# First attention's last head between the quarters of an output pair, and two tiles' residuals in the next part

### What is the reference?

```python
x = x + _L0_attn_ref(_layernorm(x), ...)   # 32 heads of 128
x = x + _L0_ffn_ref(_layernorm(x), ...)    # low-rank additions on w1, w3, w2
...
# in _L0_attn_ref, after the blockwise linear attention of all heads:
xf = attn.astype(jnp.float32)
xf = xf * jax.lax.rsqrt(jnp.mean(xf * xf, axis=-1, keepdims=True) + EPS)
normed = norm_w * xf.astype(attn.dtype)
gate = jax.nn.sigmoid(hidden_states @ gate_w.T)
return gate * normed @ out_w.T
```

### Which lines change?

The last step of the first attention becomes a function of its own on VectorE and TensorE. The quarters of the pair ahead (heads 28 and 29) stand between the last head's turned keys, scores, update and attention, and the fourth quarter stands behind the sum of squares. The last two heads get tiles of their own for high and low parts; ScalarE makes their high parts, and squares and gates the last head in halves. GpSimd adds the last squares after the last low part, ahead of the weight splits. The last output pair is made with both heads at once, in four quarters. The residuals of tiles 6 and 7, with the addition of their products, move into the feed-forward part, among its statistics; for that, the PSUM banks and some tiles are shared by both parts. The second read of the input is split into two loads. The functions keys, decay_scores, turn_keys and output_part are the bodies of the former step, score and output_pair under names of their own.

```diff
         wv_h, wv_l = sb("wv_h", [P, KT, D], F32R), sb("wv_l", [P, KT, D], F32R)
+        late = ExitStack()
+        with late:
+            def over(name, shape, dt=F32R):
+                return late.enter_context(nc.sbuf_tensor(f"a0_{name}", shape, dt))
+            g30 = [over("g30_h", [P, T]), over("g30_l", [P, T])]
+            over("under_more", [P, WP + T - 2 * T], F32)
+            g31 = [over("g31_h", [P, T]), over("g31_l", [P, T])]
...
+        LAST_O = [[w_h[:, i * D:(i + 1) * D], w_l[:, i * D:(i + 1) * D]] for i in range(2)]
+        LAST_UNITS = [TU, UNIT[0], UNIT[0], TU]
 
...
             sp.wait_ge(s("attn_done"), H0)
-            sp.dma_start(x_again[:, :, :], x_dram.rearrange("(t p) d -> p t d", p=P)).then_inc(s("x_again_in"), 16)
+            for i, (t0, t1) in enumerate(((0, 2), (2, NT))):
+                sp.dma_start(x_again[:, t0:t1, :], x_dram[t0 * P:t1 * P, :].rearrange("(t p) d -> p t d", p=P)
+                             ).then_inc(s(f"x_again_in{i}"), 16)
...
             for i in range(2):
-                split_o(NG - 1, 2 + i, 4 * NG - 2)
+                pool.wait_ge(s(f"raw_s_in{i}"), 16 * (4 * NG - 2 + i))
+                pool.wait_ge(s("p4"), 6 * NG - 1)
+                both(*LAST_O[i], raw_s[:, i, :], s("o_ready"), s("o_hi"), H0 - 2 + i)
             clear(nc, s0)
             f0_split_la(nc, pool, s2, top)
             pool.wait_ge(s2("lb_in"), 16)
             f0_split_lb(nc, pool, s2, top, 0)
-            for w in (1, 3):
-                pool.wait_ge(s2(f"w{w}_merged"), 1)
-                f0_split_w(nc, pool, s2, top, w, 0)
-            pool.wait_ge(s("squared"), H0)
+            pool.wait_ge(s("last_squared"), 2)
+            pool.wait_ge(s("last_g_ready"), 2)
             pool.wait_ge(s("sq_added"), H0 - 1)
             nc.gpsimd.tensor_tensor(sq_sum[:, :], sq_sum[:, :], sq, ALU.add).then_inc(s("sq_added"), 1)
+            pool.wait_ge(s2("w1_merged"), 1)
+            f0_split_w(nc, pool, s2, top, 1, 0)
             pool.wait_ge(s("ms_ready"), 1)
             nc.gpsimd.tensor_tensor(rms[:, :], ms[:, :], top["neg_half"][:, 0:NT], ALU.pow
                                     ).then_inc(s("rms_ready"), 1)
+            pool.wait_ge(s2("w3_merged"), 1)
+            f0_split_w(nc, pool, s2, top, 3, 0)
             for t in F0_EARLY:
                 ln_gpsimd(nc, pool, s2, b2, F0_EARLY, t)
 
...
                 step(NG - 1, j, False, True)
-            square(H0)
+            act.wait_ge(s("gated"), H0 - 1)
+            nc.scalar.activation(LAST_G[0][0], TH[2][:, :], ACT.Identity, scale=nw_half[:, H0 - 2:H0 - 1]
+                                 ).then_inc(s("g_hi"), 1)
+            for half in (1, 0):
+                act.wait_ge(s("attn_done"), H0)
+                if half == 0:
+                    act.wait_ge(s("last_gated"), 1)
+                nc.scalar.activation(halves(sq)[half], halves(SC)[half], ACT.Square).then_inc(s("last_squared"), 1)
+            for half in range(2):
+                act.wait_ge(s("last_gated"), half + 1)
+                nc.scalar.activation(halves(LAST_G[1][0])[half], halves(TH[3])[half], ACT.Identity,
+                                     scale=nw_half[:, H0 - 1:H0]).then_inc(s("last_g_hi"), 1)
             ln_scalar(nc, act, s2, b2, F0_EARLY)
 
...
+            def last_step():
+
+                g, j, n = NG - 1, G4 - 1, H0 - 1
+                p = qk_pair(g, j, True)
+                sums(p, U1_QK, n - 1)
+                states(n, j - 1)
+                more_sums(p, n, kT[:, X2])
+                last_sums(p, n, U1_QK, qT[:, X1], qT[:, X2], kT[:, X1])
+                gate(n, j - 1, 2 * NG)
+                keys(n, j)
+                add_square(n)
+                decay(n, g, j)
+                decay_scores(n, j)
+                states(H0, j)
+                add_out(2 * g, 0)
+                dve.wait_ge(s("g_hi"), n)
+                nc.vector.scalar_tensor_tensor(out=LAST_G[0][1], in0=TH[2][:, :], scalar=nw_half[:, n - 1:n],
+                                               in1=LAST_G[0][0], op0=ALU.mult, op1=ALU.subtract
+                                               ).then_inc(s("g_ready"), 1)
+                add_out(2 * g, 1)
+                dve.wait_ge(s("th_ready"), 2 * NG + 1)
+                dve.wait_ge(s("attn_done"), H0)
+                for half in range(2):
+                    if half:
+                        dve.wait_ge(s("last_squared"), 1)
+                    to = halves(TH[3])[half]
+                    nc.vector.scalar_tensor_tensor(out=to, in0=to, scalar=1.0, in1=halves(SC)[half], op0=ALU.add,
+                                                   op1=ALU.mult).then_inc(s("last_gated"), 1)
+                for half in range(2):
+                    dve.wait_ge(s("last_g_hi"), half + 1)
+                    nc.vector.scalar_tensor_tensor(out=halves(LAST_G[1][1])[half], in0=halves(TH[3])[half],
+                                                   scalar=nw_half[:, H0 - 1:H0], in1=halves(LAST_G[1][0])[half],
+                                                   op0=ALU.mult, op1=ALU.subtract).then_inc(s("last_g_ready"), 1)
+                for w in (1, 3):
+                    dve.wait_ge(s2("lora_done"), 1)
+                    dve.wait_ge(s2(f"raw{w}_in"), 16)
+                    f0_merge(nc, top, UNIT[1], w).then_inc(s2(f"w{w}_merged"), 1)
+                add_out(2 * g, 2)
...
                 step(0, j, True, False)
             with dve.Fori(1, NG - 1) as g:
                 for j in range(G4):
                     step(g, j, False, False)
-            for j in range(G4):
+            for j in range(G4 - 1):
                 step(NG - 1, j, False, True)
-            states(H0, G4 - 1)
-            for w in (1, 3):
-                dve.wait_ge(s2("lora_done"), 1)
-                dve.wait_ge(s2(f"raw{w}_in"), 16)
-                f0_merge(nc, top, UNIT[1], w).then_inc(s2(f"w{w}_merged"), 1)
-            gate(H0, G4 - 1, 2 * NG + 1)
-            gate_high(H0, G4 - 1, None)
-            gate_low(H0, G4 - 1)
+            last_step()
+
+            def add_last(i):
+
+                dve.wait_ge(s("last_done"), i + 1)
+                a = acc[:, 2 * i:2 * i + 2, :].rearrange("p a b -> p (a b)")
+                nc.vector.tensor_tensor(a, a, LAST_UNITS[i], ALU.add).then_inc(s("last_added"), 1)
+
+            add_last(0)
             dve.wait_ge(s("sq_summed"), 1)
             nc.vector.tensor_scalar(ms[:, :], SC[:, 0:NT], 1.0 / (H0 * DH0), EPS, ALU.mult, ALU.add
                                     ).then_inc(s("ms_ready"), 1)
 
             def x_out(t):
                 if t % 2 == 0:
-                    add_out(2 * NG - 1, t // 2, (UNIT[0], UNIT[1], TU, UNIT[0]))
-                    dve.wait_ge(s("out_added"), 8 * NG - 3 + t // 2)
+                    if t:
+                        add_last(t // 2)
+                    dve.wait_ge(s("last_added"), t // 2 + 1)
                 if t == 0:
                     dve.wait_ge(s("rms_ready"), 1)
-                    dve.wait_ge(s("x_again_in"), 16)
+                dve.wait_ge(s(f"x_again_in{0 if t < 2 else 1}"), 16)
                 nc.vector.scalar_tensor_tensor(out=x[:, t, :], in0=acc[:, t, :], scalar=rms[:, t:t + 1],
                                                in1=x_again[:, t, :], op0=ALU.mult, op1=ALU.add).then_inc(s("x_out"), 1)
                 dve.wait_ge(s("x_out"), t + 1)
 
-            ln_vector(nc, dve, s2, b2, F0_EARLY, x_out, lambda t: x_out(t + 4))
+            def after_low(t):
+
+                if t == 0:
+                    add_out(2 * NG - 2, 3)
+                if t < 2:
+                    x_out(t + 4)
+
+            ln_vector(nc, dve, s2, b2, F0_EARLY, x_out, after_low)
+            dve.wait_ge(s("out_added"), 8 * NG - 4)
+            dve.wait_ge(s("last_done"), 4)
 
         @block.tensor
...
+            def last_out(i):
+
+                for c in range(2):
+                    t = 2 * i + c
+                    q = slice(t * P, (t + 1) * P)
+                    out = LAST_UNITS[i][:, c * BANK:(c + 1) * BANK]
+                    for h in range(2):
+                        last = mm3(nc, out, LAST_G[h][0][:, q], LAST_G[h][1][:, q], *LAST_O[h], h == 0, h == 1)
+                last.then_inc(s("last_done"), 1)
+
+            def last_step():
+                g, j, n = NG - 1, G4 - 1, H0 - 1
+                p = qk_pair(g, j, True)
+                free = after_pair(p + 1)
+                first_products(p, [(s("plain_half"), 2), (s("th_ready"), 2 * NG + 1), (s("c21"), p)], p + 2)
+                update(n, j - 1)
+                last_products(p, p + 2)
+                attend(n, j - 1)
+                turn_keys(n, False)
+                pe.wait_ge(s("g_ready"), H0 - 2)
+                pe.wait_ge(s("o_ready"), H0 - 2)
+                output_part(2 * g, 0, free)
+                score(n, False)
+                update(H0, j)
+                output_part(2 * g, 1, free)
+                attend(H0, j)
+                output_part(2 * g, 2, free)
```

(113 more changed lines are left out.)

### What does the profiler show before the change?

One profiled execution on the slowest core, in us unless ns is written; L12 is line 12 of the kernel. 1 busy time (PEld: TensorE's weight loads), 2 busy tenths in 40 slices (PEclk: granted clock), 3 DMA queues, 4 the chain that ended last, 5 costly groups with the idle time before them and its releaser, 6 DMA issues. The chain is left out here.

```text
span 1885.8 us, 27587 instructions
## 1 busy us (share of the span) xinstructions
PE 1819.5 (96%) x10133; PEld 1431.3 (76%) x10133; DVE 1143.1 (61%) x1909; ACT 479.8 (25%) x651; POOL 999.1 (53%) x1164
## 2 busy tenths in 40 slices
PE   7999999999999999999999879998989999999999
PEld 5888888888888888888888768887754444467887
DVE  7674774774874855747747665513667888636601
ACT  4221111211211211211112121102314676653200
POOL 6686756755854846747546446544731222245432
PEclk9999999999999999999999989999997999999999
DMA  3111111111111111111101022201033333011112
GB/s 102 48 58 52 45 43 47 39 42 47 45 50 36 45 42 46 52 34 47 42 26 51 21 81 87 82 30 52 23 65 59 55 60 58 11 34 51 51 45 73
DMA packets 51702, 93.22 MB, mean 49 GB/s; under 512 B 8928, under 2 KB 14592, under 8 KB 51232
## 3 DMA queue, kind: packets, MB, share of 16 engines
q1 hardware_dynamic: 50976, 90.77, 17.3%
q10 hardware_dynamic: 640, 1.31, 0.4%
HBM read 75.79 MB, written 2.10 MB: 41 GB/s over the span
## 5 line engine op out<-in xcount | busy, mean ns | idle before, releaser
L409 POOL TENSOR_TENSOR a_w_l<-a_raw,a_w_h 128x1024 fp32r<-128x1024 f32 x96 | 205.6, 2142 | 8.0
L763 DVE TENSOR_TENSOR x<-x,a_ps 128x1024 f32<-128x1024 f32 x64 | 77.9, 1218 | 166.8 <-PE a_ps L184 166.8
L1733 ACT ACTIVATE a_pr<-a_ps 128x1024 f32<-128x1024 f32 (+1 forms) x192 | 153.4, 813 | 74.8 <-PE a_ps L1953 57.7
L1669 POOL TENSOR_SCALAR_AFFINE_SELECT a_pr<-a_pr 128x256 f32<-128x256 f32 x128 | 52.0, 406 | 194.1 <-ACT a_pr L1733 193.4
L72 POOL TENSOR_TENSOR tick<-neg_half 128x1 f32<-128x1 f32 x120 | 35.0, 292 | 218.3 <-PE a_ps L184 210.9
L184 PE MATMUL a_ps<-a_tt_h,a_w_l 128*128 128x512 f32 x376 | 147.3, 392 | 0.0
L182 PE MATMUL a_ps<-a_tt_h,a_w_h 128*128 128x512 f32 x376 | 146.8, 390 | 0.0
L183 PE MATMUL a_ps<-a_tt_l,a_w_h 128*128 128x512 f32 x376 | 146.7, 390 | 0.0
L1973 PE MATMUL a_ps<-a_K,a_Q 64*128 64x512 f32 (+2 forms) x384 | 128.6, 428 | 7.8 <-DVE a_mx L1861 2.6
L182 PE MATMUL f_ps<-xh_h,f_w_h 128*128 128x512 f32 x304 | 120.3, 396 | 7.6 <-PEq L235 5.0
L182 PE MATMUL a_ps<-xh_h,a_w_h 128*128 128x512 f32 x290 | 120.4, 415 | 3.7 <-POOL a_w_l L409 2.9
(11 more groups left out here) (248 smaller groups left out, 4673.5 us busy)
## 6 DMA issues: line engine op xcount, KB each, us to landing
a_raw<-in_a_wpair SPq DMA_DIRECT2D x96, 256.0 KB, 2.6
f_raw<-in_f_w SPq DMA_DIRECT2D x54, 256.0 KB, 2.7
a_raw_s<-in_a_wout SPq DMA_DIRECT2D x32, 256.0 KB, 2.8
a_raw_s<-in_a_wv SPq DMA_DIRECT2D x28, 256.0 KB, 2.6
a_cst<-in_a_cst SPq DMA_DIRECT2D x32, 129.0 KB
a_Q<-a_q_h SPq DMA_DIRECT2D x64, 64.0 KB
f_raw<-in_f_w SPq DMA_DIRECT2D x11, 320.0 KB, 2.9
a_K<-a_k_h SPq DMA_DIRECT2D x54, 64.0 KB
```

The source lines that it names most:

```text
L409: nc.gpsimd.tensor_tensor(to_l, src, to_h, ALU.subtract).then_inc(done, 1)
L763: nc.vector.tensor_tensor(a, a, units[i], ALU.add).then_inc(s("out_added"), 1)
L1669: nc.gpsimd.affine_select(tri, tri, [[0, 2], [1, P]], ALU.is_ge, 0.0, base=0, channel_multiplier=-1).then_inc(s("selected"), 1)
L1733: nc.scalar.activation(pr[n % SLOTS][:, 2 * i:2 * i + 2, 0:width], S[at % 2][:, :, skip:skip + width], ACT.Exp, scale=0.25).then_inc(s("sc ...
```

### How long did it take before?

| | |
|---|---|
| median of 3 runs | 1894.01 us (1885.36 to 1902.45) |
| profiled execution | 1887.87 us, span 1885.8 us |
| busy, share of the span | TensorE 96%, VectorE 61%, GpSimd 53%, ScalarE 25% |
| mean granted TensorE clock | 0.982 |

### Did it help?

Run time went down by 0.58%.

The kernel after takes 1879.94 us (median of 12 runs, 1874.10 to 1884.40) against 1886.62 us for the kernel before beside it (12 runs, 1884.84 to 1902.45). The medians are 6.7 us apart and the means 10.2 us. The ratio estimated from all these runs is 0.9942 with a 95% interval of 0.9922 to 0.9962; 0.58% of 1886.62 us is 10.9 us, and the interval allows 7.2 to 14.7 us. Runs of one kernel spread by 10 us (after) and 18 us (before), and the mean granted clock with them (0.986 in the run of 1874.10 us, 0.979 in that of 1884.27 us), so the parts of the seam are compared in the traces, not by single times.

A forecast was written before the change was run, and what follows sets the result against it. TensorE was taken to bound the kernel (busy 96% of the span). The next part starting 9.5 us earlier and gaining 1.5 us sum to 11 us of 1894, 0.6%: predicted 1883 us, range 1872 to 1894.

The forecast's parts named there:

- Idle time of TensorE in the seam: From the last even output pair's first quarter to the next part's first products: about 13.2 us idle of 50.3, to be filled.
- Start of the next part: First products behind the last output pair: to begin about 41 us after that pair's first quarter starts, 9.5 us earlier.
- the 7 allowed: Before the next part: some 7 us for waiting on the reciprocal root, clipped last tiles and handing buffers over.
- Relief of VectorE: End of first attention: two high parts up to 1.66 us, a 1.21 us addition, two 0.75 us residuals removed, about 5.9 us.
- The next part: Behind its first products: pays 2.7 us on VectorE, regains up to 2.8 us of half clock; counted gain 1.5 us.
- The sum: Whole kernel: earlier start of the next part plus the gain within it, 11 us of 1894, 0.6%.
- The other side: Last head's chain outlasts its hiding products, TensorE idles 14 us, clock drops sooner: 1897 us; slower by over 1% had 0.03.

### Why the prediction held in time, and which of its terms did not

The main cause of the 10.9 us (ratio 0.9942, 0.9922 to 0.9962) is the order of the work at the end of the first attention, on TensorE above all. Output quarters of the pair ahead now stand in and behind the last head's chain instead of in front of it, so the last head's attention begins 13.5 us behind the first product of head 30's attention (the mark) instead of 24.8 us. The tail from that attention to the next part stays about as long (29.7 against 28.8 us), since TensorE, idle for 9.8 us of it before, took up the moved quarters there and is idle for 5.0 us now.

Two experiments show it. With the relief of VectorE put back (VectorE makes the high parts, all residuals stand in the first attention) and the order kept, the stretch from the mark to the next part's low-rank product took 58.0 us, against 65.2 before and 54.2 after: 7.2 of the 10.95 us that the full change gained in the traces stayed, and the kernel took 1881.72 us (ratio 0.9942, 0.9920 to 0.9965). With the quarters put back ahead of the turned keys and TensorE kept at work by products that nothing reads, 8.0 us of the gain were lost, of which up to 1.2 us may be those products' own, and the ratio was 0.9985 (0.9964 to 1.0007). There the clock was 1.00 up to the sum of squares, and attention and sum each came 8.3 us later.

Those 8.3 us are the quarters' part of the 11.3 us by which the attention moved. The other 3.0 us are VectorE's order: in the kernel before, head 30's high and low parts, 1.51 us each, stood on VectorE ahead of the last head's keys:

```profile
1069.78 1.51 DVE L748 TENSOR_SCALAR a_g_h<-a_th,a_nw_half 128x1024 fp32r<-128x1024 f32 x1
...
1071.32 1.51 DVE L754 SCALAR_TENSOR_TENSOR a_g_l<-a_th,a_nw_half,a_g_h 128x1024 fp32r<-128x1024 f32 x1
...
1072.76 1.27 DVE L811 TENSOR_SCALAR a_k_nat<-a_ps,a_cst 128x1024 f32<-128x1024 f32 x1
```

Now they stand behind its states. With the quarters put back and these parts left there the attention begins 21.8 us behind the mark; with the high part made by VectorE again, but in its new place, it begins at 13.5 us as in the kernel after.

- Idle time of TensorE in the seam. The prediction found 13.2 idle us in 50.3 and let quarters fill them. 5.2 us in 39.9 are left. This step held.
- Start of the next part. It was to come 9.5 us earlier; it came 10.5 us earlier (39.88 us instead of 50.35). VectorE's busy time there fell from 37.8 to 32.6 us; "about 32" had been forecast. Its remaining waits were 39.9 - 32.6 = 7.3 us against the 7 allowed, though no row had shown the 7. But these two terms add up to 39 us and not to the 41 that the prediction went on with; no term stands for the 2 us between. The terms also had the weights wrong: 5.9 of the 9.5 us were to come from VectorE's relief, and all of it put back together, with the order kept, delayed the next part by only 3.2 us, while the quarters put back delayed it by 8.0 us (up to 1.2 of them the added products'). That the length came out so near is in part luck.
- Relief of VectorE. Here the step was mis-sized. The prediction counted 5.9 us of durations taken from VectorE, two high parts of up to 1.66 us among them. With the high parts put back on VectorE behind the last head's states, they took 0.75 and 0.88 us, and the sum of squares came only 0.3 us later. In the kernel before, one of them had run from 1084.70 to 1086.36 us beside GpSimd's sum of squares, which ended at 1085.80. What counted of the high parts was their place, as said above. All the relief put back together cost 3.7 us up to the low-rank product.
- The next part. It was to gain 1.5 us; it gained 0.56 (11.57 to 11.01 us). This is the second mis-sized term. In the kernel before, with TensorE kept busy up to the seam's end, this stretch ran at a clock of 1.00 and took 10.04 us, so full clock was worth 1.5 us of it, not the 2.8 that the prediction set as the most. The stretch of 11.01 us after, also at a clock of 1.00, is 1.0 us longer; the two late residuals and their addition, 2.7 us on VectorE, are what it has more. With them in place the clock no longer set its length: with the quarters put back and TensorE kept busy, the stretch ran at a mean clock of 0.85 and took 11.01 us too.
- The sum. The 11 us that were forecast and the 10.95 of the traces agree because two misses cancel: 1.0 us too little for the start of the next part and 0.9 us too much in it. The medians of 12 runs are 6.7 us apart. The 1883 us were counted from a median of 1894 us of three runs; that of the twelve was 1886.62.
- The other side. The prediction named a chain of gate, high part, sum, root and residuals so long that TensorE idles in one piece and its clock drops. The kernel after does not show it, its clock is 1.00 through the seam. With the quarters put back ahead of the turned keys a drop did occur, at another place: a wait of 2.77 us for the last head's states, and then the attention at a clock of 0.52, 6.21 us instead of 3.35.

The clock itself was worth 2.0 us of the seam and the next part in the kernel before (65.2 to 63.2 us with TensorE kept busy, one execution). Products of 512 columns start 0.43 us apart at the next part's start before and 0.23 us apart after. By the Trainium skill, page "TensorE: Matmul & The Clock Gate", section "What's actually happening", the clock has only two levels, 1.2 and 2.4 GHz; the trace agrees, as these distances are nearly two to one.

The shares do not add up exactly (7.2 or 8.0 for the order, 3.7 or 2.9 for the rest), since each was taken with the other present or absent; they are single profiled executions. What both experiments kept was not tried by itself: the last pair made with both heads at once, the last head's squares and gate made in halves, and GpSimd's sum behind the last low part. With the last two of these the sum of squares on TensorE starts 9.8 us behind the last head's attention instead of 7.2, which gives back 2.6 of the 11.3 us.

### What carries over to other kernels?

Where a serial chain (keys, scores, state, attention, gate) ends a stage, look for independent products that stand in front of it and put them into its waits and behind it: here the quarters brought the chain's end forward by 8.3 us, and head 30's high and low parts moved behind the last head's keys by 3.0 us more, at a tail 0.9 us longer. Count relief of an engine by what an instruction takes without its neighbour on another engine, and by the wait that ends last, not by the sum of removed durations. When a stage's wait grows, look at the granted clock of what follows it as well: a wait of 2.77 us cost another 2.9 us that way, in one execution.

### What did the runs show of the hardware that was not expected?

- The same high part, 128 x 1024 from SBUF to SBUF, took 1.66 us on VectorE beside a two-input sum on GpSimd and 0.75 us with GpSimd idle, in the kernel with the high parts put back on VectorE. GpSimd's line in the kernel before:

```profile
1083.41 2.39 POOL L532 TENSOR_TENSOR a_sq_sum<-a_sq_sum,a_part 128x1024 f32<-128x1024 f32 x1 [0.18 <-ACT a_part L594]
```

  The sum ends at 1085.80 us; the high part, begun at 1084.70 us, ends 0.56 us later. The Trainium skill, page "SBUF — State Buffer", section "SBUF: two separate sides", calls the port pair that VectorE and GpSimd share "an exclusive lock, not a bandwidth split". The trace agrees: the high part's length is near the rest of GpSimd's instruction plus most of its own 0.75 us. Not every VectorE instruction was held: the gate's product with the attention in PSUM, begun beside the same sum at 1083.44 us, took 1.22 us, as it did with GpSimd idle at 1058.58 us.

- Waits of nearly the same length did not always lower the clock. In the kernel before, TensorE waited 2.82 us ahead of the last head's update, and the granted clock stayed at 1.00 behind it; with the quarters put back ahead of the turned keys it waited 2.77 us ahead of the attention, and the clock fell to 0.52 for 6.21 us.

- The fourth quarter of the pair ahead, behind sixteen products of one column, ran at a clock of 0.61 in the two kernels with the residuals or the high parts put back (4.43 us each), and at 1.00 in the kernel after (2.88 us) and in that with both put back (2.89 us). The order of work ahead of it on TensorE is the same in all four, and the kernel with the residuals put back does not differ from the kernel after until behind this quarter. What decides it was not found; it makes 1.55 us of difference between executions.
